# Laying out the states of a scan at a stride of 900 elements from an offset of 2

### Which function is being tuned?

```python
def step(h, inp):
    dt_t, B_t, C_t, u_t = inp
    dA = jnp.exp(dt_t[..., None] * A)
    h = dA * h + (dt_t * u_t)[..., None] * B_t[:, None, :]
    return (h, jnp.einsum('bdn,bn->bd', h, C_t))
...
x = x + _L1_conv_ref(_gn(x), ...)   # two branches of 64 channels, 16 states, 3136 positions
```

### What does the change do?

The states get two unused elements ahead of the first unit and two behind each unit. A unit that began at element 898u now begins at element 2 + 900u. Before, even units began at a multiple of 16 bytes and odd units 8 bytes behind one; after it, all begin 8 bytes behind one. Two more elements follow the last unit, so that every tile cut later stands 20 elements (80 bytes) further on. Instructions, shapes and their order stay.

```diff
 T1 = T + 1
-ARENA = T1 * DG * (UNITS_M + DB_SLOTS) + T * (...)
+HS_PAD = 2
+ARENA = HS_PAD * (UNITS_M + 2) + T1 * DG * (UNITS_M + DB_SLOTS) + T * (...)
...
-    HS = arena.cut(UNITS_M, DG, T1)
+    arena.at = HS_PAD
+    HS = arena.cut(UNITS_M, DG * T1 + HS_PAD)[:, :, 0:DG * T1].rearrange("p u (d t) -> p u d t", d=DG)
+    arena.at += HS_PAD
     HC = arena.cut(4, DG, T)
     DB = arena.cut(DB_SLOTS, DG, T1)
```

More of the change, by code:

```diff
@@ L470 @@
 T1 = T + 1
-ARENA = T1 * DG * (UNITS_M + DB_SLOTS) + T * (DG * 4 - 2 + 4 * QUADS + C_SLOTS * HALF_UNITS + 4 + XS_SLOTS + U_SLOTS + Z_SLOTS)
+HS_PAD = 2
+ARENA = HS_PAD * (UNITS_M + 2) + T1 * DG * (UNITS_M + DB_SLOTS) + T * (DG * 4 - 2 + 4 * QUADS + C_SLOTS * HALF_UNITS + 4 + XS_SLOTS + U_SLOTS + Z_SLOTS)
 def scan_programs(nc, I, M, arena, early, bank, pairs, XH, XM, ksel, beta, s_xh, s_silu, s_om, s_ab, s_bc, between):
```

### What does the profiler show before the change?

How to read it: one execution, slowest core, us unless ns; L and a number is a source line. 1 busy time by engine, 2 the same in 40 slices (tenths; PEclk the granted TensorE clock), 3 DMA queues, 4 the chain that set the end, 5 groups by cost and what they waited for, 6 DMA issues and landing times. The chain is left out here.

```text
span 1132.8 us, 19333 instructions; the slowest of 8 cores (1124.9 to 1132.8 us)
## 1 busy us (share of the span) xinstructions
PE 863.1 (76%) x6733; PEld 357.3 (32%) x6733; DVE 802.1 (71%) x914; ACT 772.0 (68%) x1766; POOL 732.4 (65%) x494
## 2 busy tenths in 40 slices
PE   0999757767768777877766877777677879999995
PEld 0444211211122122212211222122122347766773
DVE  4254159899998999899899999999987642222222
ACT  1156668778887887787788778877853278654275
POOL 5100149999999999999999999999997200000001
PEclk9999757767778787888988888796777989999998
DMA  6700178877887777786788777877671100000001
GB/s 151 162 20 1 35 173 179 182 166 173 178 182 168 173 175 172 169 179 157 176 181 180 163 173 173 179 170 171 153 184 27 24 1 2 3 2 2 3 2 58
DMA packets 45364, 136.60 MB, mean 121 GB/s; under 512 B 12792, under 2 KB 18802, under 8 KB 45010
## 3 DMA queue, kind: packets, MB, share of 16 engines
q1 hardware_dynamic: 45266, 135.36, 53.1%
HBM read 107.81 MB, written 16.11 MB: 109 GB/s over the span
## 5 line engine op out<-in xcount | busy, mean ns | idle before, releaser
L1181 DVE TENSOR_TENSOR_SCAN a_arena<-k_pair,a_arena 128x898 f32<-128x898 f32 x224 | 449.0, 2018 | 28.4 <-ACT k_pair L1058 18.0
L713 POOL TENSOR_TENSOR a_arena<-a_arena 128x896 f32<-128x896 f32 x223 | 428.2, 1932 | 15.2 <-PE k_bank L875 10.5
L1058 ACT ACTIVATE k_pair<-a_arena,a_a_neg 128x448 f32<-128x448 f32 x448 | 265.1, 625 | 9.4 <-DVE a_arena L1181 9.1
L861 PE MATMUL k_bank<-a_B,a_sel 96*128 96x448 bf16 x224 | 100.5, 449 | 151.6 <-ACT a_BS L1030 88.4
L1167 DVE TENSOR_TENSOR a_arena<-k_bank,a_arena 128x896 f32<-128x896 f32 x140 | 150.6, 1076 | 16.9 <-PE k_bank L861 14.8
L1250 POOL TENSOR_TENSOR a_arena<-a_BS,a_arena 128x896 f32<-128x896 f32 x84 | 149.1, 1775 | 0.9 <-DMA a_arena<-dd_scratch 0.9
L1806 POOL TENSOR_TENSOR d_OUT<-d_OUT,d_X3BC 128x896 f32<-128x896 f32 x3 | 6.3, 2086 | 220.9 <-ACT d_OUT L1940 220.9
L875 PE MATMUL k_bank<-a_arena,k_ksel 128*32 128x448 f32 x896 | 130.5, 664 | 18.1 <-POOL a_arena L713 15.6
L861 PEld LDWEIGHTS k_bank<-a_B,a_sel 96*128 96x128 bf16 x224 | 23.9, 107 | 288.0 <-ACT a_BS L1030 154.2
L247 PE MATMUL k_bank<-a_arena 96*128 96x448 f32 x168 | 68.9, 566 | 31.5 <-DMA a_arena<-a_arena 30.7
L1813 PE MATMUL k_bank<-d_warm 128*128 128x448 bf16 (+1 forms) x266 | 92.3, 376 | 0.0
(11 more groups left out here) (196 smaller groups left out, 1452.5 us busy)
## 6 DMA issues: line engine op xcount, KB each, us to landing
a_arena<-c_scratch SPq DMA_DIRECT2D x224, 224.0 KB, 5.6
a_arena<-dd_scratch SPq DMA_DIRECT2D x108, 448.0 KB, 7.6
dd_scratch<-a_arena SPq DMA_DIRECT2D x28, 448.0 KB, 2.5
a_arena<-a_XH SPq DMA_DIRECT2D x112, 56.0 KB, 6.5
a_arena<-a_arena SPq DMA_DIRECT2D x12, 232.0 KB, 5.4
a_arena<-a_arena SPq DMA_DIRECT2D x12, 174.0 KB, 4.0
a_arena<-dd_scratch SPq DMA_DIRECT2D x8, 224.0 KB, 7.2
a_arena<-cw_scratch SPq DMA_DIRECT2D x4, 392.0 KB, 8.4
```

What stands on the lines that cost most here:

```text
L713: eng.tensor_tensor(HC[:, gu % 4, :, :], CS[:, g % C_SLOTS, gu % HALF_UNITS, :].unsqueeze(1).to_broadcast([P, DG, T]), HS[:, gu % UNITS_M, ...
L861: nc.tensor.matmul(BK[:, 0:T], sel[:, u, :], B3[:, k % 2, :], start=True, stop=True).then_inc(s_bsp, 1)
L1058: ins = nc.scalar.activation(decays(gu, dg), DDB[:, k % 2, br * DG + dg, 0, :], ACT.Exp, scale=a_neg[:, a:a + 1])
L1181: nc.vector.tensor_tensor_scan(h, pairs[gu % 2][:, DA_AT:DA_AT + DG * T1], b, 0.0, ALU.mult, ALU.add).then_inc(s_scan, 1)
```

### How fast was the old version?

| | |
|---|---|
| median of 3 executions | 1134.59 us (1134.0 to 1149.69) |
| profiled execution, its time | 1134.63 us |
| its span on the slowest core | 1132.8 us |
| spans of the eight cores | 1124.9 to 1132.8 us |
| TensorE, busy | 863.1 us (76%) |
| VectorE, busy | 802.1 us (71%) |
| ScalarE, busy | 772.0 us (68%) |
| GpSimd, busy | 732.4 us (65%) |

### Faster or slower?

Run time went down by 0.53%.

The changed kernel takes 1129.44 us against 1135.54 before (medians of 20 runs each); the ratio is 0.9947, with a 95% interval of 0.9931 to 0.9964. It is 6.1 us faster, and lies 1.4 us above the range that was given. (Some executions of any of these kernels run a few per cent slower, with the cores of a die at a lower granted clock; the medians take all executions, the ratios only the others.)

A forecast was written before the change was run, and what follows sets the result against it. GpSimd was taken to bound the scan stage until VectorE became the limit; 34.7 us off GpSimd would return half of VectorE's 44.0 us idle, 22 us, taking 1134.6 to about 1113 us, range 1103 to 1128.

The forecast's parts named there:

- Even units cost more because of where their states lie: GpSimd's product of states with C: 0.31 us extra for even units, on the 16-byte grid; 112 products, 34.7 us in all.
- GpSimd sets the pace of the scan stage: Scan stage, 170 to 860 us: GpSimd, busy 671.58 of 690 us, was taken as the limit, with 18.4 us of slack.
- Half of VectorE's 44.0 us of idle time comes back, 22 us: Scan stage: if VectorE and GpSimd end nearly equally loaded, about half of VectorE's idle time goes, 44.0 / 2 = 22 us.
- the prediction's other argument: Scan stage: part of VectorE's waits comes from late GpSimd, as TensorE and ScalarE stand behind its products; no separate size.
- The way to the slower side: States against moved tiles on a wider grid: all products 2.08 us, GpSimd gains 34.7 us, about 1165; slower over 2%: 0.04.

### Why was the prediction wrong in its size?

The outcome, stated outright: the layout took 34.3 us off GpSimd, and the kernel became only 6.1 us faster, because VectorE, busy nearly as long, was held up mostly by TensorE and ScalarE. Of VectorE's waits in the scan stage, 170 to 860 us, 7.2 us were for GpSimd, 16.7 for ScalarE and 14.0 for TensorE, as means of the eight cores. What GpSimd saved became idle time of GpSimd: in the sixteen middle ones of the 28 chunks of positions its work fell by 19.1 us, its idle time rose by 16.6, and the chunks became 2.5 us shorter.

- **Even units cost more because of where their states lie: right.** The forecast was 0.31 us for each of 112 products, 34.7 us in all; measured were 34.3, with the mean product going from 1932 to 1775 ns. With all eight units put on the 16-byte grid instead, and nothing else moved, it took 2092 ns and the kernel 1156.3 us.
- **GpSimd sets the pace of the scan stage: wrong.** It had been read from its busy time, 671.58 of 690 us. With half of every product left out, another 176 us off GpSimd, the kernel was still at 1120.2 us, 9.3 us less. GpSimd was one of two limits nearly level: more work on it costs time (21.0 us for 35.6), less brings little. The Trainium skill, in "Perfetto Trace Analysis", section "Identifying the Most-Contended Engine", takes the engine of the highest occupancy as the bottleneck and says to optimise it first. By that rule GpSimd was the one in this stage; the measurement decides, and here it was worth 6.1 us.
- **Half of VectorE's 44.0 us of idle time comes back, 22 us: the step that failed.** From 170 to 860 us VectorE's idle time fell from 43.8 to 39.0 us as a mean of the cores: 4.8 us came back. Halving was an assumption of even balance, not read from any wait. The waits could have been sorted by what ends them:
  - The 10.1 us of the slowest core for which the profile names no releaser end when GpSimd has written the input of a scan, 0.09 us after it, in every case. As a mean of the cores they were 7.2 us, became 3.8, and were gone with half of the products. That was the part that GpSimd could give back directly, and 7 to 10 us was a better size to forecast than 22.
  - The waits for TensorE's broadcast of B, which VectorE's inputs are made from, arise because the broadcast stands behind other matmuls, mostly of the next layer, in TensorE's own order. A typical one is 1.13 us before the change, after it, and with half of the products left out. In all they did not fall but rose, from 14.0 us to 16.6 and to 20.0.
  - The waits for the decays that ScalarE writes fell from 16.7 us to 12.7 and, with the products halved, to 9.8. So the prediction's other argument, that TensorE and ScalarE stand behind GpSimd's products and bring some of these waits with them, was right in part: TensorE's own waits for the products fell from 13.3 us to 5.5 and to 0.1. By which chain this shortened ScalarE's waits and not the broadcast's is not shown.
- **The range missed a third limit.** It was reckoned with the idle time of GpSimd and VectorE. With half of VectorE's inputs left out as well as the change, VectorE lost some 65 us of work and the time fell by only 17.4 us, to 1112.0; VectorE's wait for ScalarE's decays rose to 43.0 us. With that cut and half the products left out it came to 1097.7, and the longest waits of VectorE were for TensorE, 27.2 us, and ScalarE, 25.3. What in the order of these two ends last stays open.
- **The way to the slower side, moved tiles that spoil the products: it did not come.** All 223 products ran at the fast time. With the later tiles moved by 256 bytes instead of 80, the kernel took 1129.9 us, the same as the change. The price given for this way, about 1165 us, did not follow from its own terms: 34.7 us less 18.4 of slack are 16.3, for about 1151. With all products slow it was 1156.3.

The saving is real and is stored as slack. With half of VectorE's inputs left out in both kernels, the layout was worth 15.6 us (1127.6 against 1112.0) instead of 6.1.

### What carries over to other kernels?

An engine that is 97% busy is worth its savings only as far as the next engine waits for it. Sort the next engine's waits by what ends them, settle those without a named releaser in the timeline, and take the sum of those that the faster engine ends as the first estimate. It is no more than that: here half of that sum went (7.2 to 3.8 us), and the other waits moved both ways, ScalarE's down by 4.0 us and TensorE's up by 2.6. And when an instruction's time alternates, compare the byte offsets of its operands: eight unused bytes a unit took 0.31 us off every second product.

### What did the hardware show?

GpSimd's product of two float32 operands of 128x896 took 1775 or 2092 ns, by whether one operand's units begin 8 bytes past the 16-byte grid or on it (the grid counted from the start of the arena). The product skips the reset columns, so the two stretches of 448 that it reads begin 12 and 0 bytes past the grid in the fast layout, and 4 and 8 in the slow one. VectorE's scan, which writes the same units, took 2016 and 2019 ns in the same two layouts. GpSimd's other product, which writes VectorE's scan inputs into `DB` slots that alternate between the two places in the same way, took 1760 to 1792 ns in all 81 cases of the stage on the slowest core before the change, so its output's place did not matter. Why one operand's place does is not shown by these runs. The Trainium skill, in "GPSIMD Engine Reference", section "Elementwise — side-by-side cycle accounting", gives 4497 ns for an addition of 2048 float32 elements; scaled to 896 elements that is an estimate of 1967 ns, between the two times here.

The cores drifted further apart: 1124.9 to 1132.8 us before, 1116.7 to 1130.5 in the profiled execution after, and the metric follows the slowest. It is so in the other executions too: the median distance from the fastest core to the slowest went from 7.0 to 11.2 us, and the mean core gained 8.1 us (1130.3 to 1122.2) where the metric gained 6.1. A piece of the distance in the profiled execution is TensorE's clock. On the core of 1130.5 us and on that of 1116.7 us, 30 small matmuls of the third chunk (start, duration), and the windows of 10 us around them (busy us by engine, then the granted clock):

```profile
216.64 5.08 PE L1499 MATMUL k_bank<-k_ones,k_w_d 128*128 128x70 f32 x30
...
223.72 1.09 DVE L1170 TENSOR_TENSOR a_arena<-k_bank,a_arena 128x896 f32<-128x896 f32 x1 [3.39 <-PE k_bank L864]
```

```profile
214.50 3.37 PE L1499 MATMUL k_bank<-k_ones,k_w_d 128*128 128x70 f32 x30
...
218.90 1.09 DVE L1170 TENSOR_TENSOR a_arena<-k_bank,a_arena 128x896 f32<-128x896 f32 x1 [0.72 <-PE k_bank L864]
```

```profile
214.00:224.00 10.00, 10.00 (x60) 5.21 (x52) 6.61 (x5) 5.20 (x12) 7.44 (x6) 0.50 0.91 189
```

```profile
212.00:222.00 10.00, 9.08 (x77) 4.18 (x69) 9.28 (x7) 7.78 (x19) 9.06 (x8) 0.84 0.91 189
```

At a granted clock of 0.50, which is the lower level of 1.2 GHz, the matmuls took 5.08 us and VectorE waited 3.39 us for the broadcast behind them; at 0.84, mostly the upper level of 2.4 GHz, 3.37 and 0.72. In the 10 us before, TensorE was busy alike on both, 5.71 and 5.45 us, so that what separated them stays open. Before the change these matmuls had a median of 267 or 268 ns on all eight cores; after it they had 367 on three, the three with the longest spans (1128.4 to 1130.5 us), and 267 or 268 on the others (one profiled execution each). This does not belong to the change alone, as with all units on the 16-byte grid three cores had 367 too.
